# The last two of a core's own row tiles are prepared like the other cores' tiles

**Profiler page.** How to read it: one execution, slowest core, us unless ns; L and a number is a source line. 1 busy time by engine, 2 the same in 40 slices (tenths; PEclk the granted TensorE clock), 3 DMA queues, 4 the chain that set the end, 5 groups by cost and what they waited for, 6 DMA issues and landing times.

```text
span 2069.8 us, 30955 instructions; the slowest of 8 cores (2067.2 to 2069.8 us)
## 1 busy us (share of the span) xinstructions
PE 2053.3 (99%) x10041; PEld 953.0 (46%) x10041; DVE 1762.2 (85%) x2139; ACT 1856.5 (90%) x1161; POOL 145.9 (7%) x253
## 2 busy tenths in 40 slices
PE   7999999999999999999999999999999999999999
PEld 4544444444444444444444444444444444444444
DVE  5686889899989999888988887887887998979796
ACT  3899999999999999999998998999998998979795
POOL 1100000000000000000000000000000011101010
PEclk9999999999999999999999999999999999999999
DMA  9992234444444444449244444444445577868672
GB/s 229 197 187 92 98 131 146 138 143 144 138 142 141 139 135 135 142 135 204 83 156 154 153 174 161 144 170 167 156 170 153 163 229 215 237 174 251 187 214 92
DMA packets 99891, 331.95 MB, mean 160 GB/s; under 512 B 14571, under 2 KB 17667, under 8 KB 95507
## 3 DMA queue, kind: packets, MB, share of 16 engines
q1 hardware_dynamic: 60564, 195.74, 28.3%
q0 software_dynamic: 34416, 116.93, 22.8%
q10 hardware_dynamic: 4752, 17.30, 2.4%
HBM read 288.42 MB, written 75.05 MB: 176 GB/s over the span
## 4 chain that ended last, share of the span: by engine, by line
PE 99%; DMA 1%; DVE 0%; SPq 0%; issue 0%; DVEq 0%; ACT 0%; ACTq 0%
PE kvb L1259 24%; PE pp L667 13%; PE pp L678 13%; PE kvb L1288 9%; PE ps_o L667 7%; PE ps_o L678 7%; PE pp L1259 5%; PE pp L1288 4%; PE pp L1240 4%; PE kvb L1274 3%; PE ps_o L1240 2%; PE ps_o L1288 2%; PE kvb L723 1%; PE pp L1274 1%; PE kvb L652 1%; PE kvb L636 1%
## 5 line engine op out<-in xcount | busy, mean ns | idle before, releaser
L421 ACT ACTIVATE pln<-gi,bi 128x2048 uint16<-128x2048 bf16 x870 | 1684.0, 1992 | 94.6 <-DVE wdec L465 91.1
L465 DVE TENSOR_TENSOR wdec<-wdec,pln 128x2048 uint16<-128x2048 uint16 x903 | 1097.3, 1221 | 65.6 <-ACT pln L421 26.4
L1259 PE MATMUL kvb<-xown,wring 128*128 128x512 bf16 x2304 | 505.6, 379 | 0.0
L1259 PEld LDWEIGHTS kvb<-xown,wring 128*128 128x128 bf16 x2304 | 225.4, 98 | 272.0 <-issue 0.4
L678 PE MATMUL pp<-wv_bf,xmid 128*128 128x512 bf16 x1024 | 231.5, 379 | 0.0
L667 PE MATMUL pp<-wk_bf,xmid 128*128 128x512 bf16 x1024 | 231.3, 379 | 0.0
L1288 PE MATMUL kvb<-w3r,hT 128*128 128x512 bf16 x820 | 201.0, 379 | 0.0
L678 PEld LDWEIGHTS pp<-wv_bf,xmid 128*128 128x128 bf16 x1024 | 100.3, 98 | 120.7
L667 PEld LDWEIGHTS pp<-wk_bf,xmid 128*128 128x128 bf16 x1024 | 97.0, 98 | 105.7
L390 POOL DMA_DIRECT2D gi<-gidx x76 | 43.3, 569 | 1270.6 <-ACT pln L421 1007.4
L1288 PEld LDWEIGHTS kvb<-w3r,hT 128*128 128x128 bf16 x820 | 80.2, 98 | 96.7
(11 more groups left out here) (153 smaller groups left out, 1681.8 us busy)
## 6 DMA issues: line engine op xcount, KB each, us to landing
wring<-wh SPq DMA_DIRECT2D x86, 512.0 KB, 4.0
gi<-gidx POOLq DMA_DIRECT2D x76, 512.0 KB, 4.0
wh<-wdec POOLq DMA_DIRECT2D x67, 512.0 KB, 4.4
wh<-wdec SPq DMA_DIRECT2D x60, 512.0 KB, 3.6
xh<-xb SPq DMA_DIRECT2D x48, 512.0 KB, 4.2
xtf<-xt SPq DMA_DIRECT2D x24, 1024.0 KB, 5.4
w3r<-wh SPq DMA_DIRECT2D x41, 512.0 KB, 8.4
gi<-gidx ACTq DMA_DIRECT2D x33, 512.0 KB, 5.8
```

What stands on the lines that cost most here:

```text
L421: scalar.activation(out[:], gi[k % 2][:].bitcast(BF16), AF.Abs, bias=bi8[:, p : p + 1], scale=rsc[p]).then_inc(s_pl, 1)
L465: vector.tensor_tensor(wdec[k % 2][:], wdec[k % 2][:], pln[(7 * k + m) % NS][:], ALU.min).then_inc(s_mn, 1)
L1259: i = tensor.matmul(bank[g % 6][:], wring[k % 3][:, dc * 128 : (dc + 1) * 128], xown[:, dc, h2 * 512 : (h2 + 1) * 512], start=(dc == 0), s ...
```

**Timings so far.**

| | before |
|---|---|
| measured time, median of 3 | 2287.5 us (2228.14 to 2403.7) |
| profiled execution | 2071.37 us |
| span of the slowest core in it | 2069.8 us |
| TensorE busy | 2053.3 us (99%) |
| VectorE / ScalarE busy | 1762.2 us (85%) / 1856.5 us (90%) |
| DMA busy share, 0 to 140 us | 1.0 but for the first 10 us (0.65) |
| granted clock, mean of the 8 cores | 0.998 to 1.000 |

**Task.**

```python
xn = layernorm(x)                       # x: (2, 4096, 2048), eps 1e-5
Q = relu(xn @ Wq.T + bq) * decay        # 16 heads of 128
K = relu(xn @ Wk.T + bk) * decay
V = xn @ Wv.T + bv
KV = einsum('bhnd,bhne->bhde', K, V);  Ksum = K.sum(axis=2)
Z = 1.0 / (einsum('bhnd,bhd->bhn', Q, Ksum)[..., None] + 1e-6)
attn = (einsum('bhnd,bhde->bhne', Q, KV) * Z) @ Wo.T + bo
gate, up = xn @ lut[gate_idx].T, xn @ lut[up_idx].T     # 5504 wide, 16-entry table
return x + attn + (silu(gate) * up) @ lut[down_idx].T
```

**Patch.**

`FT` is 6. The first pass through the own tiles covers tiles 0 to 5 only: units 0 to 23 are these six tiles for each of the four weight blocks, and tiles 6 and 7 follow as units 24 to 31, four blocks each. These two are loaded transposed as middle tiles are; a row of interleaved means and reciprocal deviations goes through DRAM, and VectorE subtracts and multiplies it into `xown`, as gate and up read them from there. Units, decoding plan and later stages keep their numbers. Weight blocks 1 to 3 are thus first used at units 6, 12 and 18 instead of 8, 16 and 24, and the requests for them follow other events. The first two index tiles are requested after the second quarter of the first value weights. 12 dummy matmuls are added before the first key matmuls and 28 before the transposes of tile 2, and the first key matmuls are in another order.

```diff
...
@@ -36,13 +37,13 @@
 
 
 def unit(u):
-    if u < 32:
-        return u % 8, u // 8
-    return 8 + (u - 32) // 4, (u - 32) % 4
+    if u < 4 * FT:
+        return u % FT, u // FT
+    return u // 4, u % 4
 
 
 def first_unit(t):
-    return t if t < OT else 32 + 4 * (t - OT)
+    return t if t < FT else 4 * t
 
 
...
@@ -550,37 +554,46 @@
                 i.then_inc(s_t, 1)
 
         def mid_load_half(sync, p, g):
-            if p == OT and g == 0:
-                sync.wait_ge(s_t, 2 * 7)
+            if p == FT and g == 0:
+                sync.wait_ge(s_t, 2 * 4)
             else:
-                sync.wait_ge(s_hs, 2 * (p - OT) + g)
+                sync.wait_ge(s_hs, 2 * (p - FT) + g)
             sync.dma_start(out=xh[:], in_=xb[p * 128 : (p + 1) * 128,
                                              g * 1024 : (g + 1) * 1024]).then_inc(s_xh, 16)
 
         def mid_load_xt(sync, p):
-            if p == OT:
+            if p == FT:
                 sync.wait_ge(s_n0, 5)
                 sync.wait_ge(s_n1, 5)
             else:
-                sync.wait_ge(s_xc, p - OT)
-            sync.dma_start(out=xtf[:], in_=xt[p - OT, :, :]).then_inc(s_xt, 16)
-
-        def mid_mean_out(sync, p):
-            sync.wait_ge(s_var, p + 1)
-            if p > OT:
-                sync.wait_ge(s_md, 16 * (p - OT))
-            sync.dma_start(out=mrw[:], in_=mv[:, 0:1]).then_inc(s_mo, 16)
-
-        def mid_mean_row(sync, p):
-            sync.wait_ge(s_mo, 16 * (p - OT + 1))
-            sync.dma_start(out=mrow[p - OT : p - OT + 1, :], in_=mrw[:]).then_inc(s_md, 16)
-
-        def mid_mean_in(sync, p):
-            sync.wait_ge(s_md, 16 * (p - OT + 1))
-            sync.dma_start(out=mb[:], in_=mrow[p - OT : p - OT + 1, :].to_broadcast([128, 128])).then_inc(s_mb, 16)
+                sync.wait_ge(s_xc, p - FT)
+            sync.dma_start(out=xtf[:], in_=xt[p - FT, :, :]).then_inc(s_xt, 16)
+
+        def mid_row_out(sync, p):
+            if p < OT:
+                sync.wait_ge(s_ms, p - FT + 1)
+            else:
+                sync.wait_ge(s_var, p + 1)
+            if p > FT:
+                sync.wait_ge(s_md, 16 * (p - FT))
+            if p < OT:
+                sync.dma_start(out=mrw[:], in_=ms[:]).then_inc(s_mo, 16)
+            else:
+                sync.dma_start(out=mrw[:, 0:128], in_=mv[:, 0:1]).then_inc(s_mo, 16)
+
+        def mid_row_put(sync, p):
+            n = 256 if p < OT else 128
+            sync.wait_ge(s_mo, 16 * (p - FT + 1))
+            sync.dma_start(out=mrow[p - FT : p - FT + 1, 0:n], in_=mrw[:, 0:n]).then_inc(s_md, 16)
+
+        def mid_row_in(sync, p):
+            n = 256 if p < OT else 128
+            sync.wait_ge(s_md, 16 * (p - FT + 1))
+            sync.dma_start(out=mb[:, 0:n],
+                           in_=mrow[p - FT : p - FT + 1, 0:n].to_broadcast([128, n])).then_inc(s_mb, 16)
 
         def mid_stats(vector, p, g):
-            vector.wait_ge(s_xh, 16 * (2 * (p - OT) + g + 1))
+            vector.wait_ge(s_xh, 16 * (2 * (p - FT) + g + 1))
             vector.bn_stats(st6[:, 2 * g, :], xh[:, 0:512])
             vector.bn_stats(st6[:, 2 * g + 1, :], xh[:, 512:1024]).then_inc(s_hs, 1)
             if g == 1:
...
@@ -589,8 +602,13 @@
                 vector.drain().then_inc(s_var, 1)
 
         def mid_scale(vector, p):
+            vector.wait_ge(s_sq, p + 1)
+            if p < OT:
+                vector.tensor_copy(ms[:, 0:1], mv[:, 0:1])
+                vector.reciprocal(ms[:, 1:2], sdev[:])
+                vector.drain().then_inc(s_ms, 1)
+                return
             r = mrs[:, p % 2 : p % 2 + 1]
-            vector.wait_ge(s_sq, p + 1)
             if p >= OT + 2:
                 vector.wait_ge(s_ve, first_unit(p - 1))
             vector.reciprocal(r, sdev[:])
...
@@ -598,24 +616,45 @@
             vector.tensor_tensor(mvs[:, p % 2 : p % 2 + 1], dk_sb[:, p : p + 1], r, ALU.mult)
 
         def mid_center(vector, p):
-            vector.wait_ge(s_mb, 16 * (p - OT + 1))
-            vector.wait_ge(s_xt, 16 * (p - OT + 1))
+            vector.wait_ge(s_mb, 16 * (p - FT + 1))
+            vector.wait_ge(s_xt, 16 * (p - FT + 1))
+            if p < OT:
+                row = mb[:].rearrange("p (t c) -> p t c", c=2)
+                vector.tensor_tensor(xtf[:], xtf[:], row[:, :, 0].unsqueeze(1).to_broadcast([128, DC, 128]),
+                                     ALU.subtract)
+                vector.drain()
+                vector.tensor_tensor(xown[:, :, p * 128 : (p + 1) * 128], xtf[:],
+                                     row[:, :, 1].unsqueeze(1).to_broadcast([128, DC, 128]),
+                                     ALU.mult).then_inc(s_xc, 1)
+                return
             if p >= OT + 2:
                 vector.wait_ge(s_v, first_unit(p - 1))
-            vector.tensor_tensor(xmid[p % 2][:], xtf[:], mb[:].unsqueeze(1).to_broadcast([128, DC, 128]),
+            vector.tensor_tensor(xmid[p % 2][:], xtf[:], mb[:, 0:128].unsqueeze(1).to_broadcast([128, DC, 128]),
...
@@ -656,10 +693,14 @@
 
         def k_mm(tensor, u):
             t, j = unit(u)
-            if u > 8:
+            if u == FT + 2:
+                tensor.wait_ge(s_xb, FT)
+            elif u == FT + 3:
+                tensor.wait_ge(s_ve, u - 2)
+            elif u > FT + 3:
                 tensor.wait_ge(s_ve, u - 1)
-            if t >= OT and j == 0:
-                tensor.wait_ge(s_xc, t - OT + 1)
+            if t >= FT and j == 0:
+                tensor.wait_ge(s_xc, t - FT + 1)
             if t == 0 and j > 0:
                 tensor.wait_ge(s_wk[j], 64)
             kb = k_bank(u)
...
@@ -825,36 +873,43 @@
                     sync.wait_ge(s_n1, t - 3)
                     sync.dma_start(out=xts[t % 4][:],
                                    in_=xb[t * 128 : (t + 1) * 128, :]).then_inc(s_x[t % 4], 16)
-                    if t in (5, 7):
-                        dec_idx(sync, (t - 5) // 2)
+                sync.wait_ge(s_wv0[1], 16)
+                dec_idx(sync, 0)
+                dec_idx(sync, 1)
                 kd = 0
                 for u in range(4, NU):
-                    p, r = OT + (u - 28) // 4, (u - 28) % 4
+                    p, r = u // 4 + 1, u % 4
                     if u == 12:
                         sync.dma_start(out=bq_sb[:], in_=bq).then_inc(s_bq, 16)
-                    if u == 20:
-                        mid_load_half(sync, OT, 0)
-                        mid_load_xt(sync, OT)
                     if u >= 27 and p < NT:
                         if r == 0:
-                            mid_mean_out(sync, p)
+                            mid_row_out(sync, p)
                             if p + 1 < NT:
                                 mid_load_half(sync, p + 1, 0)
-                            mid_mean_row(sync, p)
+                            mid_row_put(sync, p)
                         elif r == 1:
-                            mid_mean_in(sync, p)
+                            mid_row_in(sync, p)
                         elif r == 3 and p + 1 < NT:
-                            if u > 27:
-                                mid_load_xt(sync, p + 1)
+                            mid_load_xt(sync, p + 1)
                             mid_load_half(sync, p + 1, 1)
                     if u == 124:
-                        sync.wait_ge(s_xc, NT - OT)
+                        sync.wait_ge(s_xc, NT - FT)
                         sync.dma_start(out=bv_sb[:], in_=bv).then_inc(s_bv, 16)
                     while PL0[kd + 1] <= PL_A[u]:
                         if gi_sync(kd + 2):
                             dec_idx(sync, kd + 2)
                         dec_out(sync, kd)
                         kd += 1
+                    for p in range(FT, OT + 1):
+                        if u == 4 * p - 10:
+                            mid_load_half(sync, p, 0)
+                        elif u == 4 * p - 7 and p < OT:
+                            mid_load_xt(sync, p)
+                            mid_load_half(sync, p, 1)
+                        elif u == 4 * p - 5 and p < OT:
+                            mid_row_out(sync, p)
+                            mid_row_put(sync, p)
+                            mid_row_in(sync, p)
                 while kd < KS:
                     dec_idx(sync, kd + 2)
                     dec_out(sync, kd)
...
@@ -924,18 +979,18 @@
                     if j == 1:
                         gpsimd.wait_ge(s_x[1], 32)
                     elif j == 2:
-                        gpsimd.wait_ge(s_n0, OT)
-                        gpsimd.wait_ge(s_n1, OT)
+                        gpsimd.wait_ge(s_n0, FT)
+                        gpsimd.wait_ge(s_n1, FT)
                     else:
-                        gpsimd.wait_ge(s_kv, 8)
+                        gpsimd.wait_ge(s_kv, FT + 3)
                     for c in range(4):
                         gpsimd.dma_start(out=wk_bf[:, j, 4 * c : 4 * c + 4, :],
```

(162 more changed lines are left out.)

**Effect.** Run time stayed within half a per cent, up by 0.21%.

| | before | after |
|---|---|---|
| measured time, median of 13 runs each | 2073.79 us | 2077.53 us |
| ratio of the times | | 1.0021 (95%: 1.0012 to 1.003) |
| span of the slowest core, profiled | 2069.8 us | 2074.8 us |
| TensorE busy | 2053.3 us | 2055.7 us |
| granted clock, 180 to 260 us, slowest core | 1.00 | 0.96 |

The kernel became 0.2% slower. With ten more runs the median of the kernel before is 2073.79 us. Some runs of either kernel take 2106 to 2508 us, and where the clocks of such a run were recorded, the cores of one die are at 0.81 to 0.94; the three times of 2228 to 2404 us that were known before lie in that range, and the ratio leaves such runs out.

What follows compares the result with a forecast made beforehand. TensorE was taken to bound the kernel almost everywhere; 1.8 + 2.3 - 0.3 gave nearly 4 us (0.2%) gained. The forecast time, 2275 us (2180 to 2350), rested on the spread of earlier measured times, not on that sum.

Steps and rivals of the forecast that it cites:

- That TensorE bounds the kernel and only its gaps and its own work count: Whole kernel: TensorE busy 2053 of 2070 us; gains come only from less TensorE work or closing gaps in the first 32 us.
- That VectorE has a unit or more of slack for the two passes on tiles 6 and 7: VectorE gets two passes of 2048 columns for each of tiles 6 and 7, with at least a unit of slack.
- 1.8 us for the transposes that TensorE no longer does: Tiles 6 and 7: two groups of eight transposes per tile leave TensorE, 0.45 us each, 1.8 us in all.
- 2.3 us from the start (clock held, 0.64 us covered), less 0.3: Start: dummies hold the clock, reordered key matmuls cover 0.64 us; 2.3 us gained, less up to 0.3 if 28 dummies overrun.
- Weights in time though they are used sooner: Key weights: block 1 needed at about 68 us instead of 87, expected near 65; block 2 needed near 111 us.
- strongest way to the slower side: Key-weight block 1 comes 3 to 8 us late, TensorE's clock falls in the wait; profiled time near 2078 us, 0.4% slower.
- The time itself, 2275 us (2180 to 2350): Whole kernel: measured time set by the earlier spread, 2228 to 2404 us, far more than by the change; within 2%: 0.70.

**Why the prediction was wrong.**

**The main cause of the outcome.** The kernel became slower (2077.53 against 2073.79 us, ratio 1.0021) because SyncE's program asks for the transposed tile 7, which must wait for the centering of tile 6, ahead of the second half of the same tile that the statistics need. The half was requested at 194.1 us and came 7.1 us later, VectorE stood still 5.8 us for it with a key eviction next in its program, and TensorE stood still 4.2 us for that eviction; its next 16 matmuls took 6.03 us instead of 3.62. That is 4.2 + 2.4 = 6.6 us on the slowest core, core 0, whose span is 2074.8 us; with the two requests swapped it is 2068.3 us. With the two requests swapped and nothing else changed the kernel took 2071.34 us, 6.2 us less. With them swapped but the half still held until the centering was done it took 2075.12 us, so 3.8 of the 6.2 us come from the late request alone and 2.4 from the 1 MB request in front of it.

**That TensorE bounds the kernel and only its gaps and its own work count** was right, and it is why one wait of 4.2 us shows in full.

**That VectorE has a unit or more of slack for the two passes on tiles 6 and 7** is the step of the mechanism that failed. The eviction behind the two passes (2 x 2.29 us) ended at 194.24 us and TensorE's matmuls that need it began at 195.90: 1.7 us of slack were left, a quarter of a unit of 7.14 us. VectorE's idle 5.8 us less these 1.7 us is about what TensorE stood. The passes alone stop nothing, as the swapped kernel has them and no TensorE wait after 50 us on any core. But the prediction counted the two passes alone and did not follow what its program, in order, would stand behind: a load whose request stood, in order again, behind another wait.

The Trainium skill, "DMA: Bandwidth & Descriptors", section "Issuing engines are not separate DMA queues", says that transfers started by different engines run on the same 16 DMA engines and interleave. No run here shows it for this request, as none asked for the half from another engine; the cure shown is a place in SyncE's own program.

**1.8 us for the transposes that TensorE no longer does.** Right in mechanism, and nearly in size. The transposes of tiles 6 and 7, 0.9 us a tile, are gone from TensorE's timeline. From the first transposes of tile 5 to the key matmuls of unit 9, with the same other matmuls in between, it took 36.5 us before and takes 34.9 us in the kernel with the two requests swapped, on each of the eight cores: 1.6 us. Core 0 before, then swapped:

```profile
56.16 0.61 PE L548 MATMUL ps_t<-eye_sb,xn 128*128 128x128 bf16 x8
...
92.67 3.62 PE L667 MATMUL pp<-wk_bf,xown 128*128 128x512 bf16 x15
```

```profile
57.62 0.61 PE L552 MATMUL ps_t<-eye_sb,xn 128*128 128x128 bf16 x8
...
92.54 3.61 PE L708 MATMUL pp<-wk_bf,xown 128*128 128x512 bf16 x16
```

The swapped kernel has this gain and the new start, and is 1.3 us below the kernel before (2071.34 against 2072.63 us, ratio 0.9992, 0.998 to 1.0004), which is near the expected size but not clear of zero.

**2.3 us from the start (clock held, 0.64 us covered), less 0.3.** Wrong: the new start (40 more dummy matmuls, another order of the first key matmuls) put alone into the kernel before gave 2072.59 against 2072.63 us. Two things were missed. The low clock was read off one core: in 20 to 40 us the granted clock of the kernel before is 0.83, 0.91 and 0.84 on cores 1, 2 and 7 and 1.00 on the five others. The slowest of these five ended at 2069.1 us and the slowest core of all at 2069.8, so by this one profile a clock held on the three could give 0.7 us at most. And the time won early is handed on to the next arrival: TensorE then waits for the next piece of key weights (2.1 us on the slowest core of that run) or, in the changed kernel, for the normalized tile 4 (0.94 + 0.24 us at 46 us). It came to the transposes of tile 5 no sooner: at 55.4 to 57.8 us on the eight cores before, 56.4 to 59.1 with the new start alone, 57.2 to 58.1 in the swapped kernel. Tile 4 itself was normalized later in these profiles (median of the eight cores 45.9, 47.2 and 47.2 us), and why stays open. Without the 40 dummies the swapped kernel took 2071.51 us, 0.2 us more.

**Weights in time though they are used sooner.** Right: block 1 of the key weights landed by 66.8 us and was used from 70.2 us (forecast: 65 and 68), and no later block was waited for. The forecast's strongest way to the slower side, that this block comes late, did not happen; the 2078 us given for it is near the measured time by chance.

**The time itself, 2275 us (2180 to 2350).** Wrong by its base: three measured times of the kernel before, 2228 to 2404 us, were taken as its level, and the change was to be lost in their spread. With ten more its median is 2073.79 us, 2.4 us above the profiled execution of 2071.37 us with all eight cores at clock 0.998 to 1.000, and that execution, less or plus a few us, was the right base.

**What to carry to other kernels.**

When a change adds loads to a program that issues them in order, list for each what it waits for and what stands behind it: an urgent small load must not stand behind one that waits for a buffer. Follow the same for each in-order engine that consumes them, since an average of 85% busy says nothing of what a wait of 6 us will hold up. A gap filled at the start pays only as far as the next data comes sooner, and a clock read from one core should be looked up on all of them.

**What was not expected of the hardware.**

Waits of like length cost more or less according to what the clock did. In the changed kernel TensorE waited 2.75 us on core 1 and 3.15 us on core 3 before the same 16 matmuls; the timelines of core 1 and of core 3:

```profile
204.95 3.61 PE L726 MATMUL ps_o<-wv_bf,xown 128*128 128x512 bf16 x16 [2.75 <-DVE kbuf L749]
```

```profile
205.50 5.30 PE L726 MATMUL ps_o<-wv_bf,xown 128*128 128x512 bf16 x16 [3.15 <-DVE kbuf L749]
```

Core 1 stays at 1.00; core 3 falls to 0.83 in 200 to 210 us, which is a mix of the two levels of 2.4 and 1.2 GHz, and loses 1.7 us more. Waits of 3.7 to 4.5 us cost 1.3 to 2.7 us on top on cores 0, 2, 4, 6 and 7, and not in the order of their lengths: 4.50 us on core 6 gave 4.93 us for the 16 matmuls, 3.69 us on core 7 gave 6.35. The Trainium skill, "TensorE: Matmul & The Clock Gate", section "What's actually happening", calls the slow matmuls at the start of a kernel "run-variable" in number. The trace shows the like behind a wait in mid-kernel: eight such matmuls took 3.57 us at the low level and 1.89 us at the high one, so by an estimate 6 to 13 of the 16 were slow on these cores and on core 3, and none on cores 1 and 5.

At the start of the kernel the length of a wait did not settle it either. In the kernel before, waits of 2.06 and 2.09 us for the first key weights left the clock at 1.00 on cores 0 and 6, and one of 2.00 us on core 7 was followed by eight matmuls in 3.57 us. The 40 added dummies did not hold the clock on the core where a wait of 2.09 us followed them, and five of eight cores kept it at 1.00 without them.

How soon a load lands differed between neighbouring cores. With the two requests swapped and the half of tile 7 still held until tile 6 is centered, the half (0.5 MB, with the 1 MB request right behind it) landed within 3.2 to 3.7 us on cores 0, 3, 4 and 7 and within 5.6 to 6.7 us on cores 1, 2, 5 and 6; between 193 and 201 us the first four moved 218 to 245 GB/s each, the others 144 to 188. In nine of the twelve runs of this kernel, for 34 of the 36 pairs of cores 0 and 1, 2 and 3, 4 and 5, 6 and 7, one core of the pair took 2.7 to 4.3 us longer than the other, and which of the two it was changed from run to run. So it is no property of a core. What the two cores of a pair do to each other's loads was not measured, and the cause stays open.
